# Own and local token tiles placed between the remote ones in the first stage; pooled products in banks 0 and 1

### Which function is being tuned?

```python
x = x + attn(layernorm(x))        # 16 query heads, 4 key/value heads, half of each head with rope
x = x + ffn(layernorm(x))         # 2048 -> 8192 relu^2 -> 2048, plus x @ expert_weight * top-2 gate

# attn: keys and values of the first 3072 positions are averaged in blocks of 64
pool = lambda a: concat([a[:, :, :remote].reshape(B, HKV, 48, 64, d).mean(axis=3), a[:, :, remote:]], axis=2)
k_sem2, k_geo2, v2 = pool(k_sem), pool(k_geo), pool(v)
scores = q_sem @ k_sem2.T / sqrt(32) + q_geo @ k_geo2.T / sqrt(32)
probs = softmax(where(k_pos <= pos, scores * exp(logit_scale), -1e9))
x = x + (probs @ v2) @ Wo
```

### What does the change do?

The order of the tiles of the first stage becomes a table: `t` is now a place in the order and `ORDER[t]` the tile. Own tiles 0 to 12 keep their places, tiles 24 to 31 and the own tiles 16 and 20 go to places 15 to 28, and remote tiles fill the places that are left, 29 to 31 among them. Each of the steps 11 to 34 gets one projection. The loads of `wkvb` are at steps 9 to 12 where they were at 10, 12, 14 and 16. The pooled products are at step 34, after the last tile, in banks 0 and 1. The split of the normalization is by a count of the remote tiles; 12 are on ScalarE as before.

```diff
-        is_own = lambda t: t % 4 == 0
-        is_local = lambda t: t >= NTR
-        on_act = [t < NTR and t % 4 >= 2 for t in range(NT)]
+        PLACE = {0: 0, 4: 4, 8: 8, 12: 12, 18: 16, 28: 20, 22: 24, 27: 28,
+                 15: 25, 17: 26, 19: 27, 20: 29, 23: 30, 24: 31}
+        others = iter([i for i in range(NTR) if i % 4])
+        ORDER = [PLACE[t] if t in PLACE else next(others) for t in range(NT)]
+        is_own = lambda t: ORDER[t] % 4 == 0
+        is_local = lambda t: ORDER[t] >= NTR
+        OWN = [t for t in range(NT) if is_own(t)]
+        LOCAL = [t for t in range(NT) if is_local(t)]
+        TURNED = [t for t in range(NT) if is_own(t) or is_local(t)]
+        on_act = [t not in TURNED and (t - len([u for u in TURNED if u < t])) % 3 != 0 for t in range(NT)]
...
-        xslot = lambda t: t % 3 if is_local(t) else t // 4 % 3
-        kvstep = lambda t: t + 3
-        QFIRST = {0: 11, 4: 13, 8: 15, 12: 17, 16: 19, 20: 23, 24: 27, 28: 31}
-        qparts = lambda t: 2 if t in (16, 20) else 1
-        ktstep = lambda t: t + 5
-        PPSTEP, KPSTEP, NSTEP = 30, 32, 37
+        xslot = lambda t: TURNED.index(t) % 3
+        KVSTEP = {15: 19, 17: 20, 19: 23, 20: 24, 22: 25, 23: 28, 24: 29, 27: 30}
+        QFIRST = {0: 11, 4: 13, 8: 15, 12: 17, 18: 21, 22: 26, 27: 31, 28: 33}
+        qstep = lambda t, seg: QFIRST[t] + seg
+        ktstep = lambda t: KVSTEP[t] + 2
+        qtstep = lambda t: qstep(t, 1) + 3
+        PPSTEP, KPSTEP, NSTEP = 34, 36, 38
...
-                e.dma_start(out=xt_[t % NX], in_=IN['xb'][128 * t:128 * (t + 1)]).then_inc(d_x[t % NX], 16)
+                e.dma_start(out=xt_[t % NX], in_=IN['xb'][128 * ORDER[t]:128 * (ORDER[t] + 1)]).then_inc(d_x[t % NX], 16)
...
-                if s in (10, 12, 14, 16):
-                    i = s // 2 - 5
+                if s in (9, 10, 11, 12):
+                    i = s - 9
                     wait_norm(e, s)
...
                 if s == PPSTEP:
-                    e.wait_ge(s_te, gbase[NTR])
-                    e.wait_ge(s_qf, 2 * len([i for i in range(0, NT, 4) if qlast(i, 1) < s]))
+                    e.wait_ge(s_te, gbase[NT])
                     for k in range(KD):
-                        op = e.matmul(pv(2560, 128, 0, NPOOL), XP[:, k, 0, :],
+                        op = e.matmul(pv(0, 128, 0, NPOOL), XP[:, k, 0, :],
...
-                                op = e.matmul(pv(2048 + 128 * cs + 8 * i, 8, 0, NPOOL), XP[:, k, 1 + 2 * i + cs, :],
+                                op = e.matmul(pv(512 + 128 * cs + 8 * i, 8, 0, NPOOL), XP[:, k, 1 + 2 * i + cs, :],
                                               geo, start=(k == 0), stop=(k == KD - 1))
```

More of the change, by code:

```diff
@@ L285, in build_program @@
+        is_own = lambda t: ORDER[t] % 4 == 0
[4 more added lines that the diff above has]
+        on_act = [t not in TURNED and (t - len([u for u in TURNED if u < t])) % 3 != 0 for t in range(NT)]
         XD = NT - sum(on_act)
         POOLG = ((0, 6), (6, 5), (11, 5))
-        ngr = [3 * (not is_local(t)) + 4 * (is_own(t) or is_local(t)) for t in range(NT)]
+        ngr = [3 * (not is_local(t)) + 4 * (t in TURNED) for t in range(NT)]
@@ L288, in build_program @@
         gbase = [sum(ngr[:t]) for t in range(NT + 1)]
-        xslot = lambda t: t % 3 if is_local(t) else t // 4 % 3
-        kvstep = lambda t: t + 3
-        QFIRST = {0: 11, 4: 13, 8: 15, 12: 17, 16: 19, 20: 23, 24: 27, 28: 31}
-        qparts = lambda t: 2 if t in (16, 20) else 1
-        qfirst = lambda t, seg: QFIRST[t] + qparts(t) * seg
-        qlast = lambda t, seg: qfirst(t, seg) + qparts(t) - 1
-        ktstep = lambda t: t + 5
-        qtstep = lambda t: qlast(t, 1) + 3
-        PPSTEP, KPSTEP, NSTEP = 30, 32, 37
+        xslot = lambda t: TURNED.index(t) % 3
@@ L301, in build_program @@
+        KVSTEP = {15: 19, 17: 20, 19: 23, 20: 24, 22: 25, 23: 28, 24: 29, 27: 30}
[4 more added lines that the diff above has]
+        PPSTEP, KPSTEP, NSTEP = 34, 36, 38
         b7 = [u for s in range(NSTEP) for u in
-              [("k", t, 0) for t in range(NTR, NT) if ktstep(t) == s]
-              + [("q", t, g) for t in range(0, NT, 4) if qtstep(t) == s for g in range(2)]
+              [("k", t, 0) for t in LOCAL if ktstep(t) == s]
+              + [("q", t, g) for t in OWN if qtstep(t) == s for g in range(2)]
@@ L304, in build_program @@
               + [("p", 0, 0)] * (s == KPSTEP)]
-        qsegs = [(t, seg) for s in range(NSTEP) for t in range(0, NT, 4) for seg in range(2)
-                 if qlast(t, seg) == s]
+        qsegs = [(t, seg) for t in OWN for seg in range(2)]
         def wait_norm(e, t):
@@ L313, in wait_xnT_free @@
         def wait_xnT_free(e, t):
[L315 to L319, removed]
+            k = TURNED.index(t) - 3
+            if k >= 0 and is_own(TURNED[k]):
+                e.wait_ge(s_q, qsegs.index((TURNED[k], 1)) + 1)
+            elif k >= 0:
+                e.wait_ge(s_kv, LOCAL.index(TURNED[k]) + 1)
         NW, NSIDE = 32, 7
@@ L359, in sync_program @@
             e.dma_start(out=xt_[0], in_=IN['xb'][0:128]).then_inc(d_x[0], 16)
-            e.dma_start(out=xt_[1], in_=IN['xb'][128:256]).then_inc(d_x[1], 16)
-            for t in range(2, NT):
+            for t in range(1, NT):
                 if t >= NX:
                     wait_norm(e, t - NX)
-                e.dma_start(out=xt_[t % NX], in_=IN['xb'][128 * t:128 * (t + 1)]).then_inc(d_x[t % NX], 16)
+                e.dma_start(out=xt_[t % NX], in_=IN['xb'][128 * ORDER[t]:128 * (ORDER[t] + 1)]).then_inc(d_x[t % NX], 16)
                 if t == 5:
@@ L432, in gpsimd_program @@
                                 in_=IN['wkv'][4 * i:4 * i + 4].rearrange("k p c -> p k c")).then_inc(d_wkv, 16)
[L433 to L448, removed]
+                for n, t in enumerate(OWN):
+                    if qstep(t, 1) + 1 == s:
+                        j = ORDER[t] // 4
+                        e.wait_ge(s_qf, 2 * n + 2)
+                        if n >= 2:
+                            e.wait_ge(s_qr, 4 * (n - 1))
+                        rope(qf[n % 2], qswp[n % 2], H, qtc_v[:, 16 * j:16 * (j + 1)],
+                             qts_v[:, 32 * j:32 * (j + 1)], s_qr, n)
+                for n, t in enumerate(LOCAL):
+                    if KVSTEP[t] + 1 == s:
+                        i = ORDER[t] - NTR
+                        e.wait_ge(s_kb, n + 1)
+                        if n >= 3:
+                            e.wait_ge(s_kr, 4 * (n - 2))
+                        rope(kbf[n % 3], kswp[n % 3], HKV, ktc_v[:, 16 * i:16 * (i + 1)],
+                             kts_v[:, 32 * i:32 * (i + 1)], s_kr, n)
             wait_norm(e, NT - 1)
@@ L580, in token_groups @@
                         op = e.matmul(pv(512 * (G % 4) + KINDS * i, KINDS), x[:, 128 * (k0 + i):128 * (k0 + i + 1)],
-                                      poolb[:, KINDS * t:KINDS * (t + 1)], start=True, stop=True)
+                                      poolb[:, KINDS * ORDER[t]:KINDS * (ORDER[t] + 1)],
+                                      start=True, stop=True)
                 else:
@@ L600, in tensor_program @@
                 t = s - 2
-                tq = [(i, seg) for i in range(0, NT, 4) for seg in range(2) if qfirst(i, seg) <= s <= qlast(i, seg)]
-                kv = s - 3 if NTR <= s - 3 < NT else None
+                tq = [(i, seg) for i in OWN for seg in range(2) if qstep(i, seg) == s]
+                tk = [i for i in LOCAL if KVSTEP[i] == s]
                 n = ngr[t] if 0 <= t < NT else 0
@@ L609, in tensor_program @@
                     ks = list(range(KD * g // max(n, 1), KD * (g + 1) // max(n, 1)))
-                    if kv is not None:
+                    for i in tk:
                         if g == 0:
-                            e.wait_ge(s_te, gbase[kv + 1])
-                            if kv == NTR:
+                            e.wait_ge(s_te, gbase[i + 1])
+                            if i == LOCAL[0]:
                                 e.wait_ge(d_wkv, 64)
                             else:
-                                e.wait_ge(s_v, kv - NTR)
-                        project(kv, wkvb, slice(0, 512), 6, ks, s_kv)
+                                e.wait_ge(s_v, LOCAL.index(i))
+                        project(i, wkvb, slice(0, 512), 6, ks, s_kv)
                     for i, seg in tq:
[L619 to L622, removed]
+                        if g == 0:
                             e.wait_ge(s_te, gbase[i + 1])
@@ L626, in tensor_program @@
                             else:
[L627 to L630, removed]
+                                e.wait_ge(s_qf, 2 * OWN.index(i) - 1 + seg)
                         project(i, wqb, slice(512 * seg, 512 * seg + 512), 4 + seg, ks, s_q)
                 if s == PPSTEP:
-                    e.wait_ge(s_te, gbase[NTR])
-                    e.wait_ge(s_qf, 2 * len([i for i in range(0, NT, 4) if qlast(i, 1) < s]))
+                    e.wait_ge(s_te, gbase[NT])
```

(49 more changed lines are left out.)

### What did one profiled run look like?

How to read it: one execution, slowest core, us unless ns; L and a number is a source line. 1 busy time by engine, 2 the same in 40 slices (tenths; PEclk the granted TensorE clock), 3 DMA queues, 4 the chain that set the end, 5 groups by cost and what they waited for, 6 DMA issues and landing times.

```text
span 1523.2 us, 21198 instructions; the slowest of 8 cores (1516.8 to 1523.2 us)
## 1 busy us (share of the span) xinstructions
PE 1344.2 (88%) x7883; PEld 650.7 (43%) x7883; DVE 563.7 (37%) x895; ACT 350.3 (23%) x646; POOL 225.5 (15%) x193
## 2 busy tenths in 40 slices
PE   2267895689988999999999999999999999999993
PEld 1134473244445444444444444444444444444441
DVE  5647804687764000023123033032132032142187
ACT  4547623444552211100100100100100100100132
POOL 1022402043331200000000000000000000000067
PEclk9999977699976999999999999999999999999997
DMA  9978305922301991920921912912913804801167
GB/s 237 271 196 248 128 3 141 143 87 81 112 37 37 171 168 21 168 51 13 168 41 24 170 29 35 160 28 46 156 20 56 152 15 66 142 14 28 35 214 235
DMA packets 45523, 157.90 MB, mean 104 GB/s; under 512 B 5360, under 2 KB 16240, under 8 KB 38000
## 3 DMA queue, kind: packets, MB, share of 16 engines
q0 software_dynamic: 31696, 86.72, 35.3%
q1 hardware_dynamic: 13728, 69.83, 13.5%
HBM read 226.48 MB, written 16.78 MB: 160 GB/s over the span
## 4 chain that ended last, share of the span: by engine, by line
PE 76%; DMA 8%; DVE 6%; issue 5%; ACT 4%; POOL 0%; DVEq 0%; POOLq 0%; ACTq 0%; SPq 0%
PE PSA L841 27%; PE PSA L826 25%; PE PSA L568 7%; PE PSA L592 5%; DMA arena<-wu 4%; PE PSA L524 3%; DMA arena<-xb 3%; DMA arena<-wq 2%; PE PSA L649 1%; PE PSA L517 1%; PE PSA L744 1%; PE PSA L557 1%; PE PSA L585 1%; PE PSA L779 1%; DVE arena L1002 1%
## 5 line engine op out<-in xcount | busy, mean ns | idle before, releaser
L841 PE MATMUL PSA<-arena 128*128 128x512 bf16 x2048 | 444.9, 379 | 6.1 <-DVE arena L1034 4.8
L826 PE MATMUL PSA<-arena 128*128 128x512 bf16 x2048 | 444.3, 379 | 2.7 <-DMA arena<-wu 1.3
L841 PEld LDWEIGHTS PSA<-arena 128*128 128x128 bf16 x2048 | 200.1, 98 | 249.7 <-issue 10.8
L826 PEld LDWEIGHTS PSA<-arena 128*128 128x128 bf16 x2048 | 199.9, 98 | 245.9 <-issue 5.9
L1045 DVE TENSOR_TENSOR arena<-PSA,arena 128x512 f32<-128x512 f32 x256 | 176.7, 690 | 231.1 <-PE PSA L841 230.9
L1245 ACT ACTIVATE arena<-PSA 128x1024 bf16<-128x1024 f32 x64 | 65.5, 1024 | 772.7 <-PE PSA L826 772.7
L1034 DVE TENSOR_TENSOR arena<-arena 128x1024 bf16<-128x1024 bf16 x64 | 44.3, 692 | 501.3 <-ACT arena L1245 501.3
L592 PE MATMUL PSA<-arena 128*128 128x512 bf16 x384 | 102.0, 393 | 18.5 <-DMA arena<-wq 15.3
L568 PE MATMUL PSA<-arena 128*128 128x512 bf16 x512 | 111.3, 379 | 0.8 <-ACT arena L1111 0.8
L493 POOL DMA_DIRECT2D arena<-wu x59 | 31.4, 533 | 432.3 <-PE PSA L826 432.3
L854 DVE BATCH_NORM_STATS2 stat<-arena 128x6 f32<-128x512 f32 x128 | 78.9, 679 | 26.6 <-DMA arena<-xb 26.2
(11 more groups left out here) (129 smaller groups left out, 982.1 us busy)
## 6 DMA issues: line engine op xcount, KB each, us to landing
arena<-xb SPq DMA_DIRECT2D x40, 1024.0 KB, 10.3
arena<-wu POOLq DMA_DIRECT2D x64, 512.0 KB, 12.5
arena<-wd POOLq DMA_DIRECT2D x8, 4096.0 KB, 30.8
arena<-we POOLq DMA_DIRECT2D x4, 2048.0 KB, 24.9
x1sp<-arena SPq DMA_DIRECT2D x8, 1024.0 KB, 4.2
arena<-x1sp SPq DMA_DIRECT2D x8, 1024.0 KB, 8.4
out<-arena SPq DMA_DIRECT2D x14, 512.0 KB, 4.8
arena<-wq POOLq DMA_DIRECT2D x8, 512.0 KB, 15.3
```

The costliest lines, as they stand in the source:

```text
L826: op = e.matmul(pv(512 * pb, 512), wub[m % NWU][:, k, :], xn2Tv[:, k, 512 * seg:512 * (seg + 1)], start=(k == 0), stop=(k == KD - 1))
L841: op = e.matmul(pv(512 * (4 + c), 512), hv[:, k, 128 * tt:128 * (tt + 1)], wdb[g % 2][:, k, 512 * c:512 * (c + 1)], start=(k == 0), stop=( ...
```

### How long did it take before?

| What | Before |
|---|---|
| median of 3 executions (range) | 1526.87 us (1523.66 to 1582.86) |
| profiled execution | 1524.78 us |
| its span, slowest core (all cores) | 1523.2 us (1516.8 to 1523.2) |
| TensorE busy | 1344.2 us, 88% |
| VectorE / ScalarE / GpSimd busy | 563.7 / 350.3 / 225.5 us |
| chain that ended last: PE / DMA / DVE | 76% / 8% / 6% |
| query, key and value projections (L592) | 384 matmuls, 102.0 us |
| first stage ends (last of L679) | about 251 us |

### What was predicted before the run?

The prediction took loads to bound the first stage from about 100 to 160 us and TensorE from 165 us on. 14 won, plus 2, less 3, gives about 13 us: 1526.9 less 13 is 1514 us, range 1503 to 1525.

### What happened to the run time?

About level: a run takes 0.35% less time than it did.

The kernel after the change takes 1521.24 us (median of 20 executions, 1519.72 to 1524.89) where the kernel before takes 1526.84 on the same chip; the ratio is 0.9965 with a 95% interval of 0.9953 to 0.9978, so 5.3 us (3.4 to 7.2) faster. Seven of the 20 executions before took 1582 to 1755 us, in a slower state of the chip, and the ratio leaves them out. The profiled execution took 1519.72 us, its span on the slowest core is 1518.2 us. That core is number 1; in the profile before it was core 2.

The account below looks back on a forecast made before the run.

Parts of the forecast that it names:

- 16 won and 3 lost: First stage: 14 us idle time from 100 to 160 us plus 2 behind it, less 3 for the pooled products' exposed chain.
- The stretch from 100 to 160 us goes at the pace of the loads: First half of the first stage: loads set the pace, DMA share 0.92, 0.95 and 0.63, leaving TensorE 14.1 us idle.
- The projections moved into the idle time win 14 us, and 2 more behind 160 us: First stage: a third to half of the projections move into steps waiting for loads, winning 14 us plus 2 behind.
- The earlier loads of the key and value weights help a little: First stage: loading wkvb earlier should relieve the loads after 100 us by a little; no size given.
- The products at the end show their chain, 2 to 3 us: End of first stage: nothing hides the pooled products' short chain over VectorE, ScalarE and last transposes, costing perhaps 2 to 3 us.
- The weights asked for before the products count as nothing: Output projection's weights are asked for before the pooled products; counted as nothing.
- Everything behind the first stage only shifts: After the first stage: everything should only shift, with no gain or loss of its own counted.
- the gain: First stage: 14 us won by filling idle time from 100 to 160 us, plus 2 behind it.
- the tail: Pooled products' short chain at the end of the first stage, no longer hidden: perhaps 2 to 3 us, counted as 3.

### Why the gain came out smaller than predicted

The kernel became 5.3 us faster (ratio 0.9965, 0.9953 to 0.9978) where about 13 us were predicted, 16 won and 3 lost. The main cause of the difference is a collision that the prediction counted as nothing: the loads of the output projection's weights (8 MB read) and of the residual input (3 MB) wait for the projections and ropes, not for the pooled products. The last projection now comes before the 512 small pooled products and not after them, so the loads run beside the products, and these take 25.2 us in place of 18.1. With both loads held until the products are done, the products are back at 18.5 us, the first stage is 5.4 us shorter than after the change, and the whole takes a ratio of 0.9902 (0.9873 to 0.9931). With an extra 5 MB load put beside the products of the kernel before, they take 23.4 us and the kernel gets slower, 1.005 (1.0032 to 1.0067). So the loads are shown to be both needed and enough for the slow products.

**How the loads do it.** The stops come after blocks of 128 matmuls, each with its weight load, that is 256 instructions; a block of these lasts 5.28 us, and between the starts of blocks there are 7.02 us (224.22, 231.24, 238.26) while the DMA share is 1.01 and 1.02. No other engine releases them. What does is seen in the records of single DMA packets. The DMA queue of kind "instruction" that is counted with 66 packets and 1.08 MB carries TensorE's instructions: at 256 instructions each, as the blocks show, they hold 16 896, and TensorE's matmuls and weight loads are 15 766. On the slowest core of the kernel after, one such packet lands inside each stop:

| TensorE stops, us | packet, start to end, us | TensorE goes on, us |
|---|---|---|
| 220.82 | 221.83 to 222.75 | 224.22 |
| 229.50 | 228.87 to 229.78 | 231.24 |
| 236.52 | 235.99 to 236.89 | 238.26 |

All eight cores show this, and so do three other kernels run with loads beside the products: each of the 78 stops of over 0.5 us ends 0.9 to 1.6 us after such a packet has landed. In four kernels without such loads, the one before among them, no core stops for that long. So TensorE waits for its next instructions; that is shown. The packets themselves are no slower beside the loads (median 0.94 us, where it was 0.98 before), but they start late: while the products of the kernel after run, no two start less than 6.4 us apart, where before they came every 3.5 to 5.6 us. Why they start late, at a DMA share of 1.0, no run took apart. The Trainium skill, in "Runtime: NRT & Kernel Launch", section "Instruction fetch mechanics", says that instructions come by DMA in blocks of 16 KiB or 256 instructions; the trace agrees, with stops every 256 instructions and packets of 16.4 KB. The Trainium skill, in the same section, also calls the cost of crossing a block "mostly hidden"; beside loads at a DMA share of 1.0 the traces of the slowest cores show 1.5 to 4.0 us for one.

Point by point:

- *The stretch from 100 to 160 us goes at the pace of the loads.* Wrong, though the DMA share was 0.92 to 0.95. In the trace before, VectorE waited only 1.6 us for tiles of tokens from 95 to 165 us, and the chain of waits of that stretch has no DMA piece among its largest. This is the wait (us, times, longest), and then the chain's shares by line:

```profile
DVE stat L854 <- DMA arena<-xb: 1.6, 1, 1.6
by line: PE PSA L592 41.5%; issue 17.7%; ACT arena L1138 9.1%; PE PSA L580 6.8%; ACT arena L1145 4.8%; PE PSA L585 4.5%; ACT arena L1170 3.4%; PE PSA L667 3.4%; POOL arena L411 1.9%; POOL arena L414 1.7%; POOL arena L416 1.7%; ACT stat L108
```

  The chain goes back and forth between TensorE and the copies out of PSUM on ScalarE. With the loads of the key and value weights moved earlier alone, the DMA share from 120 to 140 us fell to 0.63 and TensorE's busy time stayed at 14.35 us, and the kernel took a ratio of 0.9979 (0.9951 to 1.0006).
- *The projections moved into the idle time win 14 us, and 2 more behind 160 us.* That they fill idle time was right, the size was not: 11.1 us. Of the 14.1 us idle from 100 to 160 us, 6.8 were filled (52.7 us busy for 45.9). Behind 160 us nothing was won: up to the last projection TensorE idles 7.9 us on the slowest core, where it idled 7.2. The projections also got a little cheaper, 100.1 us in place of 102.0: the granted clock from 100 to 160 us is 1.00 on every core (its upper level, 2.4 GHz, all the time), where it was 0.91 to 0.97 while TensorE idled more. These rows are of the slowest cores and add up to 8 us; the 11.1 are of the medians over the cores, and the rest is not taken apart. The copies stay in every step, and so do the waits for them. In the kernel after, the chain from 95 to 165 us is 63.3% projections, where it was 41.5%.
- *The earlier loads of the key and value weights help a little.* Alone they don't measurably, but the new order needs them: with the old load steps the first key and value projection waits for weights that are asked for at 119.6 us and land at 133.4, and the whole gain is gone (0.9998, 0.9978 to 1.0019).
- *The products at the end show their chain, 2 to 3 us.* From their last matmul to the last ones of the first stage (L679) it takes 6.1 us, where the last projection before the change needed 5.7: 0.4 us.
- *The weights asked for before the products count as nothing.* This is the step that failed: the products take 7.1 us longer beside the loads.
- *Everything behind the first stage only shifts.* Nearly. L679 starts 3.8 us earlier in the medians of the cores, the last matmul of the feed-forward rounds 5.2 us earlier. Most of the other 1.4 us come in the expert projection: before, TensorE waited 0.4 to 2.7 us for its weights on six of the eight cores, after the change on none.

Put together, 11.1 won, 0.4 and 7.1 lost and 1.4 won behind make 5.0 us, beside the 5.3 measured. Without the collision the sum would be about 12 us, close to the 13 forecast, but that would have been luck in part: the gain was put 4.9 us too high, the tail 2.6 us too dear, and the 1.4 us behind were not forecast.

### What carries over to other kernels?

Before moving work across a point that releases loads, look what starts there: a load that was harmless beside long matmuls can stop a run of several hundred very short ones. A high DMA share says that the engines are busy, not that anyone waits: look in the waits and the chain for a piece that a load ended before counting idle time as time of the loads. And when a consumer moves earlier, check when its data land before counting the earlier load as a gain of its own.

### What did the runs show of the hardware?

- Loads that fill the DMA engines (share 0.97 to 1.04) stop TensorE in runs of short matmuls: 512 matmuls with 8 columns took 20.8 to 26.6 us over the cores in place of 17.6 to 18.8, with single matmuls unchanged at 180 to 182 ns. Each stop ends 0.9 to 1.6 us after a 16.4 KB packet of the instruction queue has landed. It happened with loads of GpSimd's queue alone (23.4 us) and with SyncE's alone (22.8 us).
- The same 5 MB load beside the projections, matmuls with 512 columns, made no difference that could be measured (1.001, 0.9984 to 1.0035).
